# Eight-core vision transformer layer: a quarter of the block-diagonal keys on GpSimd, merged value evictions, scores before key transposes, class rows stored first

**Profile.** One profiled execution on the slowest core, in us unless ns is written; L12 is line 12 of the kernel. 1 busy time (PEld: TensorE's weight loads), 2 busy tenths in 40 slices (PEclk: granted clock), 3 DMA queues, 4 the chain that ended last, 5 costly groups with the idle time before them and its releaser, 6 DMA issues.

```text
span 77.1 us, 1442 instructions; the slowest of 8 cores (76.2 to 77.1 us)
## 1 busy us (share of the span) xinstructions
PE 69.4 (90%) x542; PEld 52.6 (68%) x542; DVE 39.6 (51%) x150; ACT 28.1 (36%) x67; POOL 12.3 (16%) x41
## 2 busy tenths in 40 slices
PE   3999979999999989998996999798979999999950
PEld 3847658897659778796875756586458944898710
DVE  1035111979729577494982689653953730331030
ACT  1602234332351081200265847876155985100000
POOL 6609178400140310000000000000600000000000
PEclk9999999999999999999999999999999999999999
DMA  0989999999997999798999720000000000001100
GB/s 2 240 179 221 272 301 343 323 274 241 337 204 163 239 247 207 200 202 166 378 424 370 299 120 4 0 0 0 8 0 0 0 0 0 8 0 51 51 0 10
DMA packets 3772, 11.73 MB, mean 152 GB/s; under 512 B 669, under 2 KB 2709, under 8 KB 3541
## 3 DMA queue, kind: packets, MB, share of 16 engines
q1 hardware_dynamic: 3478, 11.53, 55.7%
q10 hardware_dynamic: 288, 0.12, 0.6%
HBM read 11.44 MB, written 0.22 MB: 151 GB/s over the span
## 4 chain that ended last, share of the span: by engine, by line
PE 57%; DVE 17%; ACT 9%; DMA 9%; issue 3%; SPq 2%; DVEq 0%; ACTq 0%
PE PSUM L381 53%; DMA W1K<-w1k 9%; DVE ODD L857 2%; DVE TAPP L857 2%; DVE ST L951 2%; ACT P L791 2%; ACT L773 2%; PE PSUM L678 2%; DVE MX L1024 1%; PE PSUM L578 1%; SPq L353 1%; SPq L352 1%; DVE P L1027 1%; ACT KV L800 1%; PE PSUM L593 1%
## 5 line engine op out<-in xcount | busy, mean ns | idle before, releaser
L381 PE MATMUL PSUM<-WARM 128*128 128x256 f32 x40 | 12.1, 450 | 1.2 <-DVE WARM L849 1.2
L381 PEld LDWEIGHTS PSUM<-WARM 128*128 128x128 f32 x40 | 8.9, 230 | 3.7 <-DVE WARM L849 1.2
L381 PE MATMUL PSUM<-CURA,DG 128*128 128x144 f32 (+2 forms) x48 | 7.2, 303 | 0.6 <-ACT CURA L761 0.3
L381 PEld LDWEIGHTS PSUM<-CURA,DG 128*128 128x128 f32 x48 | 6.7, 189 | 1.2 <-issue 0.9
L381 PE MATMUL PSUM<-X,WE 128*128 128x196 f32 (+1 forms) x48 | 6.9, 335 | 0.0
L1147 POOL TENSOR_SCALAR_AFFINE_SELECT DG<-V 128x1024 f32<-128x1024 f32 x4 | 4.4, 1093 | 15.1 <-DVE TL L894 6.3
L381 PEld LDWEIGHTS PSUM<-X,WE 128*128 128x128 f32 (+1 forms) x48 | 5.6, 163 | 1.3 <-issue 0.8
L854 DVE TENSOR_TENSOR SD<-W1K 128x192 f32<-128x192 f32 x6 | 2.3, 428 | 6.5 <-DMA W1K<-w1k 6.5
L1190 POOL TENSOR_TENSOR H2B<-H,BC 128x192 f32<-128x192 f32 x2 | 1.2, 588 | 27.4 <-DVE H L1043 27.4
L767 ACT ACTIVATE DEV<-MV,EPSC 128x1 f32<-128x1 f32 x6 | 1.5, 289 | 8.8 <-DVE MV L955 8.8
L381 PE MATMUL PSUM<-X2T,MW 96*128 96x180 f32 x24 | 4.2, 321 | 0.5 <-ACT X2T L834 0.5
(11 more groups left out here) (167 smaller groups left out, 118.9 us busy)
## 6 DMA issues: line engine op xcount, KB each, us to landing
A<-a SPq DMA_DIRECT2D x2, 2880.0 KB, 33.0
MW<-mw SPq DMA_DIRECT2D x2, 576.0 KB, 19.5
PW<-pww SPq DMA_DIRECT2D x2, 448.0 KB, 8.5
X<-x SPq DMA_DIRECT2D x3, 196.0 KB, 5.6
W1K<-w1k SPq DMA_DIRECT2D x3, 192.0 KB, 4.5
WE<-plw SPq DMA_DIRECT2D x3, 192.0 KB, 7.2
BC<-bcw SPq DMA_DIRECT2D x1, 384.0 KB, 10.4
WQK<-wqk SPq DMA_DIRECT2D x1, 288.0 KB, 10.9
```

The source lines that it names most:

```text
L381: return nc.tensor.matmul(out, lhsT, rhs, start=start, stop=stop)
```

**Starting point.**

- time, median of 3 runs: 79.0 us (78.84 to 79.71)
- time of the profiled execution: 78.84 us
- its span, slowest of 8 cores: 77.1 us (cores 76.2 to 77.1)
- busy share: TensorE, VectorE, ScalarE, GpSimd: 90%, 51%, 36%, 16%
- granted TensorE clock, mean per core: 0.998 to 1.000
- chain that ended last: TensorE 57%, VectorE 17%, ScalarE 9%, DMA 9%
- VectorE's eight block-diagonal multiplies (L1015): 43.12 to 45.08 us
- VectorE's first maximum of the scores (L1024): starts at 45.36 us
- ScalarE's last exponential, of unit 1 (L791): 49.41 to 49.85 us
- store of plain rows, issue to landing: 1.6 us

**Reference program.**

```python
# h: (32, 51, 192), after the stem; 12 heads of width 16
q, k, v = jnp.split(layernorm(h) @ w_qkv, 3, axis=2)          # v is not used
attn_score = jnp.einsum('binh,bjnh->bijn', q, k) * W ** -0.5
attn_weight = softmax(attn_score, axis=2)
h = h + jnp.einsum('bijn,bjnh->binh', attn_weight, k).reshape(B, S, W) @ w_out
t = layernorm(h)
# rows 6..50 of each image: the plain block
patch_out = gelu(t[:, 6:] @ moe0_W1 + b1) @ moe0_W2 + b2
# rows 0..5 (class rows): two expert ways of 5 experts each, gated by a softmax over two logits
cls_outs[i] = sum_n g[:, n] * (gelu(tok @ A1_W[a_n] + A1_b[a_n]) @ A2_W[c_n] + A2_b[c_n])
h = h + concatenate([cls_out, patch_out])
```

**Modification.** There are four edits. One of the four masks (h = 3) of the block-diagonal keys is multiplied on GpSimd, under a semaphore of its own. The four ScalarE copies of a unit's values become two, each for both images. TensorE computes the scores of unit 0 before it transposes the keys of unit 0, and those of unit 1 before the key transposes of unit 1. At the end, the down projection of unit 0 is cut in two around the last transposes of the experts' hidden rows; that of unit 1 comes after the second expert matmul, in two halves around the sum of the ways; its rows are added on VectorE and stored last, after the class rows.

```diff
@@ block.sync
-            for u in range(NU):
-                sp.wait_ge(y_ready, u + 1)
-                sp.dma_start(out_main[:, tile_rows(u)], Y[:, tile_rows(u)]).then_inc(main_stored, 16)
+            sp.wait_ge(y_ready, 1)
+            sp.dma_start(out_main[:, tile_rows(0)], Y[:, tile_rows(0)]).then_inc(main_stored, 16)
             sp.wait_ge(yc_ready, 1)
             sp.dma_start(out_cls, YC[:, :]).then_inc(cls_stored, 16)
+            sp.wait_ge(y_ready, 2)
+            sp.dma_start(out_main[:, tile_rows(1)], Y[:, tile_rows(1)]).then_inc(main_stored, 16)
@@ block.tensor
                         if u == 0:
-                            pe.wait_ge(bd_ready, 4 * (k + 1))
+                            pe.wait_ge(bd_ready, 3 * (k + 1))
+                            pe.wait_ge(bd_pool, k + 1)
...
+            pe.wait_ge(q_ready, 2)
+            scores(0)
             pe.wait_ge(k_ready, 2)
             transpose_keys(0)
-            pe.wait_ge(q_ready, 2)
-            scores(0)
+            scores(1)
             transpose_keys(1)
-            scores(1)
...
-            def main_down(u):
-
-                for c in range(HC):
+            def main_down(u, chunks):
+
+                for c in chunks:
                     last = mm(PSUM[:, DOWN_BANK[u], 0:D], HIDT[:, c, u, :], MW2[:, c * D:(c + 1) * D],
                               c == 0, c == HC - 1)
-                last.then_inc(down_done, 1)
+                return last
...
-            main_down(0)
+            main_down(0, range(0, CPH))
             transpose_hidden(2, [128, HQ - 128])
-            main_down(1)
+            main_down(0, range(CPH, HC)).then_inc(down_done, 1)
...
             last.then_inc(e2_done, 1)
+            main_down(1, range(0, CPH))
             pe.wait_ge(eu_ready, 1)
             mm(out_cls_rows, CST[:, C_SUM:C_SUM + CT], EU[:, :], False, True).then_inc(sum_done, 1)
+            main_down(1, range(CPH, HC)).then_inc(down_done, 1)
@@ block.scalar
-                    for i in range(NP):
-                        src = PSUM[half, KT_BANK[n], i * D:(i + 1) * D].rearrange("p (a d) -> p a d", d=2 * DH)
-                        last = nc.scalar.activation(KV[half, NP * n + i, r:NH:2, 0:DH], src[:, :, r * DH:(r + 1) * DH], ACT.Copy)
-                    last.then_inc(kv_ready, 1)
+                    src = PSUM[half, KT_BANK[n], 0:NP * D].rearrange("p (i a d) -> p i a d", i=NP, d=2 * DH)
+                    nc.scalar.activation(KV[half, NP * n:NP * (n + 1), r:NH:2, 0:DH], src[:, :, :, r * DH:(r + 1) * DH],
+                                         ACT.Copy).then_inc(kv_ready, 1)
@@ block.vector
-                for h in range(4):
+                for h in range(3):
                     nc.vector.tensor_scalar(BD[0:parts, h, k, :, :], KT2[0:parts, k, :, 0, 0:S],
                                             CST[0:parts, C_HEAD + h:C_HEAD + h + 1], None, ALU.mult).then_inc(bd_ready, 1)
...
+            dve.wait_ge(hx_done, 3)
+            for piece in range(3):
+                last = nc.vector.tensor_copy(*from_expert4(piece))
+            last.then_inc(hx_second, 1)
+            main_rows(0)
...
             nc.vector.tensor_copy(YC[:, :], PSUM[0:NCT, CLS_BANK, 0:D]).then_inc(yc_ready, 1)
+            main_rows(1)
@@ block.gpsimd
+            gp.wait_ge(ld_cst, 16)
+            for k, parts in enumerate((DA, DB)):
+                gp.wait_ge(k_ready, k + 1)
+                gp.tensor_scalar(BD[0:parts, 3, k, :, :], KT2[0:parts, k, :, 0, 0:S],
+                                 CST[0:parts, C_HEAD + 3:C_HEAD + 4], None, ALU.mult).then_inc(bd_pool, 1)
```

More of the change, by code:

```diff
@@ L190, in vit_tower @@
             sem(n) for n in ("qk_done", "q_ready", "k_ready", "bd_ready", "kt_done", "kv_ready"))
+        bd_pool = sem("bd_pool")
         s_done, smax, d_ready, p_ready, pt_done, pt_act, pt_dve = (
@@ L1109, in _, with main_rows @@
                 nc.vector.tensor_copy(*from_expert3(n)).then_inc(hx_second, 1)
[L1111 to L1116, removed]
+            def main_rows(u):
                 dve.wait_ge(down_done, u + 1)
```

**Estimate beforehand.** The prediction took the end to be bound by TensorE, and in the attention ScalarE's queue to become the chain. It summed 79.0 - 0.75 (end) - 0.1 (attention) to about 78.2 us, range 77.7 to 79.0.

**Effect.** New time over old: 1.018, so slower.

The changed kernel is slower: 82.12 us median of 12 executions (80.29 to 83.32), against 78.92 us for the kernel before in the same runs (78.44 to 79.71). In all 12 executions at least one core lost part of TensorE's clock, in ten of them down to a mean of 0.957 or 0.958. The ratio of the two kernels, 1.018 with a 95% interval of 1.014 to 1.023, counts only the other two executions (80.38 and 80.29 us, lowest core 0.978), and so it is smaller than that of the medians (1.041). The kernel before had no core under 0.993 in 24 executions beside the experiments, so the fall of the clock is a part of the result.

A forecast was written before the change was run, and what follows sets the result against it.

The forecast's parts named there:

- The end gains 0.75 us: Program end: unit 1's down projection fills TensorE's gap of about 1.5 us; 0.85 less about 0.1 for the larger store.
- The scores start 0.35 us earlier: Attention: queries ready at 44.36, so the scores of unit 0 start 0.35 us earlier, VectorE ahead by as much.
- GpSimd's two multiplies take 0.6 us each and end in time: Attention masks: GpSimd's two multiplies, about 0.6 us each as its add of similar size, end by 44.4.
- The key transposes start behind 0.7 us of scores: Attention, TensorE: key transposes start near 45.1 behind 0.7 us of score matmuls; values(0) moves from 44.91 to 46.2.
- The merged value copies give back 0.2 us: Attention, ScalarE: merged values(1) gives back 0.2, so the last exponential ends near 49.75 for 49.85.
- A net gain in the attention of 0 to 0.15 us: Attention as a whole: earlier scores mostly lost to later value copies, leaving a gain of 0 to 0.15 us.
- the way to the other side: Attention masks: GpSimd multiplies at 1.6 us each make unit 0's scores 1.4 us late; kernel about 79.65 us.
- The strongest way to slower: Attention masks: GpSimd at 1.6 us each, second multiply ending at 46.3, kernel about 79.65 us.

**Why the prediction was wrong.**

**The main cause** of the slower time is that the scores of unit 0 now come ahead of its key transposes on TensorE. That reordering alone, put into the kernel before, took it from 78.82 to 81.70 us; taking it out of the changed kernel brought 82.12 down to 79.26 us with all the rest of the change in place; and reordering unit 1 alone cost nothing (78.76 us). It costs in two ways, and GpSimd's mask adds a smaller loss of its own.

**First, 0.8 us on every core.** TensorE has a wait in this place: the queries arrive 1.8 us after the first key copy starts, the last masked keys 2.65 us after (2.5 us in the kernel before). Before, the key transposes of unit 0 (0.99 us) filled it, and ScalarE copied the values while it had nothing else. In the new order TensorE idles 0.81 us and 0.56 us between weight loads (0.49 and 0.19 us between matmuls), the transposes follow, and the value copies come to stand ahead of the first exponentials in ScalarE's queue. From the first key copy to the last copy of transposed probabilities (the attention stretch) it is 8.48 us for 7.69 us; with the order alone changed it is 8.44 us.

**Second, the clock of TensorE.** In all 12 executions of the changed kernel one core or more fell to half clock for a time; in 24 executions of the kernel before no core's mean was under 0.993. On the profiled core the clock was at 0.50 from about 47.7 to 51.1 us, after the waits between 42.8 and 44.5 us, and the stretch took 9.65 us instead of 8.48. On a core with a mean clock of 0.957 (the kernel with the new order alone) the stretch took 10.36 us instead of 8.44 and the next part, to ScalarE's first copy of X2T, 7.36 instead of 6.82 us, 2.46 us together. The slowest core sets the time, and ten of the 12 executions had one at 0.957 or 0.958. The median of the longest core span rose from 77.15 us (24 executions before) to 80.0 us. Of these 2.85 us a core at full clock accounts for 0.73 (0.79 in the attention less the 0.06 us that the changes at the end of the program give net), so about 2.1 us are the clock's. That it is the waits which lower the clock is shown by two dummy matmuls (on zeros, result unused) put into them: no core under 0.998 in four executions, and 80.61 us although the dummies themselves lengthened the stretch by 0.37 us. Without them 20 of 21 executions with the new order had a core at 0.978 or less. Why one core falls and another with the same waits does not, the traces do not tell. The Trainium skill (TensorE: Matmul & The Clock Gate, section "A second HAM failure mode: psum-queue depth-cycling") describes a kernel in which short idle times between groups of matmuls let the gate swing between its two levels. The trace agrees that the levels are 0.50 and 1.00, and that short waits, 0.49 and 0.19 us between matmuls, are enough.

**Beside these, 0.4 us outside the core spans.** With GpSimd's mask in the program the time exceeds the longest core span by 2.12 us (12 executions of the changed kernel, 2.08 to 2.19), without it by 1.72 us (24 executions before, 1.67 to 1.77). With all masks back on VectorE and everything else as changed it is 1.72 us, with the old order but GpSimd's mask kept it is 2.10 us: it follows the mask and its semaphore, and not the order. What it is spent on stays open. With the 2.85 us above it makes 3.25 us, against 3.20 us between the medians.

Point by point:

- *The end gains 0.75 us.* Wrong in size. The last store is issued only 0.24 us earlier after the first X2T copy (17.99 for 18.23 us), and the program ends 0.18 us later after it (2.02 for 1.84 us), so 0.06 us are left; with the end alone the kernel took 78.91 us for 79.02, ratio 0.999. The mis-sized term is what follows the expert matmuls: from their end to the last store's issue 2.65 us were predicted (71.8 to 74.45), and it took 3.22 us (73.04 to 76.26 on the profiled core). Half of the down projection, the sum and the second half were reckoned at 2.2 us and took 2.79 us (73.04 to 75.83): 1.0 us for the first half was 1.18 us from start to start, 0.1 to 0.2 us for the sum was 0.44 us, and the three groups start with 0.30, 0.23 and 0.30 us without a weight load, which were given no price. The larger store costs 0.18 us, not 0.1 us.
- *The scores start 0.35 us earlier.* Right: the queries were the last to come, and the score weights are loaded 1.83 us after the key copy starts (1.8 was predicted).
- *GpSimd's two multiplies take 0.6 us each and end in time, so the masks are off the path.* Wrong. GpSimd took 0.81 us each and ended 2.30 us behind the start of the first key copy instead of 1.8, later than the queries, and VectorE's six beside it took 2.11 us, more than its eight before (1.97 us): the median of one rose from 316 to 442 ns. The masks were complete 2.65 us after the key copy's start, against 2.50 us before. The cost was taken from an add of GpSimd running alone, and VectorE's share beside it was given no price.
- *The key transposes start behind 0.7 us of scores, and values(0), the copy of unit 0's values, at 46.2 us.* This is the step that failed at full clock. The prediction had the right mechanism and too small a number: it expected values(0) 3.6 us after the key copy starts, and it was 4.30 us, as the scores were not 0.7 us without a break but waited for the masks inside, so that the transposes started 1.38 us behind the first score weights. With all masks back on VectorE it is still 4.16 us, so the masks on VectorE alone would have made the same wait.
- *The merged value copies give back 0.2 us.* About half: two take 0.69 us where four took 0.80 us, and the stretch is 0.1 us shorter with them (8.33 against 8.44 us, both with the new order and all masks on VectorE).
- *A net gain in the attention of 0 to 0.15 us.* The last exponential came 0.79 us later instead: the first ones ended 0.72 us later, and ScalarE waited 0.21 us for the transposed keys of unit 1, a wait that the prediction did not have.
- *The clock.* It was in neither the sum nor the way to the other side, which put it at nothing without a reason. The kernel before ran at 0.998 to 1.000 on all cores, with dummy matmuls in several of its waits, and the prediction did not ask what a new wait on TensorE does to it. This is the larger part of the loss, about 2.1 of 3.2 us.
- *The strongest way to slower*, GpSimd at 1.6 us a multiply, was not what happened: they took 0.81 us. GpSimd's mask is worth about 0.15 us in the stretch in either order, and the 0.4 us outside the spans, which the prediction did not have.

**What to carry to other kernels.**

Before work is moved on an engine, look at what it hides: a group that looks like it stands in the way of others may be what fills a wait for operands, and moved behind them it is added to the chain in full, on that engine and on the one that reads its result. Here such waits cost twice, as the clock fell behind them, so a reorder that opens waits on TensorE, even two of 0.8 and 0.6 us between weight loads, is to be judged on the granted clock of all cores over many executions, not on one core's trace. A filler must be shorter than the wait that it fills, and its length is to be read from the wait, as one that ran over cost 0.37 us. And the core spans are to be compared with the time of the whole execution: 0.4 us of this change stand in no core's trace.

**What the runs showed of the hardware.**

- GpSimd's multiplies slow VectorE's beside them (float32, SBUF to SBUF, one factor per partition). VectorE's median for one rose from 316 to 442 ns while GpSimd's two, 0.81 us each, ran beside it. GpSimd's were not measured alone. The Trainium skill (SBUF — State Buffer, section "Who interferes with whom") states that the two engines share a pair of ports as an exclusive lock, and that when VectorE works in a mode that uses both its pairs, which a multiply of this kind can enter, whoever issues first keeps the shared pair for its whole instruction and the other is blocked. The trace agrees that GpSimd hinders VectorE but shows no wait for a whole instruction: during GpSimd's first multiply, 42.60 to 43.45 us, one of VectorE's ended at 43.20 us and another began. Which mode VectorE was in, no run here shows.
- The granted clock fell some microseconds behind the waits, not in them: on one core the waits were between 42.8 and 44.5 us, the fall at 47.7 us and the return at 51.1 us; on another core and kernel it fell at about 46.5 and was back at about 53.3 us (from means of 0.63 and 0.67 in windows of 2 us).
- Cores with waits equal to 0.01 us differ: in one execution seven kept full clock and one did not. The slowest of eight sets the time: 36 of the 96 core spans of the changed kernel have a mean clock of 0.978 or less, and they fall on all 12 executions.
- The time of the whole execution exceeded the longest core span by 2.04 to 2.19 us in the 24 executions with GpSimd's mask and by 1.67 to 1.82 us in the 47 without it.
